# First-layer bias of a two-layer graph network as one bf16 product per batch

### Which function is being tuned?

```python
def layer0(X, adj, W, b):
    deg = jnp.clip(jnp.sum(adj, axis=1, keepdims=True) + 1.0, 1.0, None)
    h_neigh = (adj @ X + X) / deg
    z = jnp.concatenate([X, h_neigh], axis=1) @ W + b     # W 128x64, b 64
    out = jax.nn.relu(z)
    return out / jnp.maximum(jnp.linalg.norm(out, axis=1, keepdims=True), 1e-12)
def layer1(features, adj, W):
    neigh = adj @ features / (jnp.sum(adj, axis=1, keepdims=True) + 1.0)
    return jnp.concatenate([features, neigh], axis=-1) @ W.T
x = layernorm(x + layer0(x, adj, W0, b0))
x = layernorm(x + layer1(x, adj, W1))
```

### What does the change do?

The row of bias was added by four float32 products of one row (`ones_f` x `b0_sb`) per batch, each behind the product of its 64 columns. Now the bias is split once, on VectorE in row block 2, into three bf16 parts that sum to it, one on each of three partitions, and repeated four times to 256 columns. Each batch starts with one bf16 product of three rows and 256 columns, and the four float32 products of the weights add to it. Three transfers on ScalarE's queue bring the bias to three partitions in place of one, and TensorE's first wait for the weights covers them.

```diff
--- before.py
+++ after.py
@@ -158,7 +158,13 @@
         w1_raw = sb("w1_raw", [F, P], F32)
         w1_sb = sb("w1_sb", [P, F], F32)
         w2_sb = sb("w2_sb", [F, 2 * F], F32)
-        b0_sb = sb("b0_sb", [1, F], F32)
+        b0_sb = sb("b0_sb", [3, F], F32)
+        b0_rest = sb("b0_rest", [3, F], F32)
+        b0_sum = sb("b0_sum", [3, F], F32)
+        b0_one = sb("b0_one", [3, F], F32)
+        b0_part = sb("b0_part", [3, F], BF16)
+        b0_rows = sb("b0_rows", [3, BR, F], BF16)
+        ones_bf = sb("ones_bf", [3, P], BF16)
 
         x_in = xl[:, :, 0:F]
         acc = xl[:, :, F:2 * F]
@@ -189,6 +195,7 @@
         s_w1t = sem("s_w1t")
         s_w1 = sem("s_w1")
         s_w2 = sem("s_w2")
+        s_b0 = sem("s_b0")
         s_xhi = sem("s_xhi")
         s_xlo = sem("s_xlo")
         s_e = sem("s_e")
@@ -401,7 +408,14 @@
                 pe.wait_ge(s_catt, e + 1)
                 if e:
                     pe.wait_ge(s_acc, e)
-                dense_products(cat_t, w0_sb, True).then_inc(s_zps, 1)
+                if e == 0:
+                    pe.wait_ge(s_b0, 1)
+                nc.tensor.matmul(z_flat[:, 0:BR * F], ones_bf[:, :], b0_rows[:, :, :].rearrange("p k f -> p (k f)"),
+                                 start=True, stop=False)
+                for k in range(BR):
+                    last = nc.tensor.matmul(z_flat[:, k * F:(k + 1) * F], cat_t[:, k, :], w0_sb[:, :],
+                                            start=False, stop=(k == BR - 1))
+                last.then_inc(s_zps, 1)
 
             def transpose_h(e):
                 pe.wait_ge(s_hn, e + 1)
@@ -472,7 +486,7 @@
 
             pe.wait_ge(s_const, 1)
             pe.wait_ge(s_pow, 1)
-            pe.wait_ge(s_w, 48)
+            pe.wait_ge(s_w, 80)
             nc.tensor.transpose(c_ps[:, 0, 0:F], w1_raw[:, :], ident[0:F, 0:F])
             for i in range(2):
                 last = nc.tensor.transpose(c_ps[0:F, 1 + i, 0:F], w1_raw[:, i * F:(i + 1) * F], ident[0:F, 0:F])
@@ -528,7 +542,8 @@
         def _(act):
             act.dma_start(w0_sb[:, :], w0[:, :]).then_inc(s_w, 16)
             act.dma_start(w1_raw[:, :], w1[:, :]).then_inc(s_w, 16)
-            act.dma_start(b0_sb[0:1, :], b0.unsqueeze(0)).then_inc(s_w, 16)
+            for i in range(3):
+                act.dma_start(b0_sb[i:i + 1, :], b0.unsqueeze(0)).then_inc(s_w, 16)
 
             halves = [a_in[:, i, :].bitcast(U16).rearrange("p (b two) -> p b two", two=2)[:, :, 1]
                       for i in range(R)]
@@ -728,6 +743,20 @@
                 link(nc.vector.tensor_scalar(w2_sb[:, 0:F], w2_sb[:, 0:F], GS, None, ALU.mult))
                 nc.vector.tensor_scalar(w2_sb[:, F:2 * F], w2_sb[:, F:2 * F], 2 * GS / CS, None,
                                         ALU.mult).then_inc(s_w2, 1)
+
+            def bias():
+
+                link(nc.vector.memset(ones_bf[:, :], 1.0))
+                link(nc.vector.tensor_copy(b0_rest[:, :], b0_sb[:, :]))
+                link(nc.vector.memset(b0_sum[:, :], 0.0))
+                for i in range(3):
+                    link(nc.vector.tensor_copy(b0_part[:, :], b0_rest[:, :]))
+                    link(nc.vector.tensor_copy(b0_one[:, :], b0_part[:, :]))
+                    link(nc.vector.scalar_tensor_tensor(out=b0_sum[:, :], in0=b0_one[:, :], scalar=ident[0:3, i:i + 1],
+                                                        in1=b0_sum[:, :], op0=ALU.mult, op1=ALU.add))
+                    link(nc.vector.tensor_tensor(b0_rest[:, :], b0_rest[:, :], b0_one[:, :], ALU.subtract))
+                nc.vector.tensor_copy(b0_rows[:, :, :], b0_sum[:, :].unsqueeze(1).to_broadcast([3, BR, F])
+                                      ).then_inc(s_b0, 1)
 
             def compare(n, c):
                 t = n * NC + c
@@ -929,6 +958,8 @@
                     split_x(3)
                 if n == 1:
                     weights()
+                if n == 2:
+                    bias()
                 if 2 <= n < 6:
                     guard_x(n - 2)
                 if e >= 0 and k == 2:
```

### What did one profiled run look like?

The page is one execution under the profiler, slowest core; times in us unless marked ns, Lnnn a source line. Parts: engine busy times, 40 slices in busy tenths (PEclk is TensorE's granted clock), DMA queues, the critical chain, the costliest instruction groups (busy, mean ns, idle before and its releaser), DMA issues.

```text
span 792.3 us, 28217 instructions
## 1 busy us (share of the span) xinstructions
PE 697.7 (88%) x11285; PEld 638.3 (81%) x11285; DVE 709.1 (90%) x2687; ACT 621.0 (78%) x848; POOL 201.7 (25%) x302
## 2 busy tenths in 40 slices
PE   1477868888898889999999999999999999999992
PEld 0467757777787778888889989899999989889992
DVE  4699977989999999999999999989999989878894
ACT  4798887989898989898988889787878889740037
POOL 2262513535413133334222030201102020201024
PEclk9988896989999999999999999999999999999997
DMA  9999999999999999999999999999999999800004
GB/s 304 388 419 419 419 419 401 408 420 410 421 417 416 415 416 395 421 393 421 390 417 385 404 381 393 372 344 384 345 411 361 404 350 368 314 2 2 2 15 96
DMA packets 46121, 274.56 MB, mean 347 GB/s; under 512 B 12642, under 2 KB 12706, under 8 KB 13218
## 3 DMA queue, kind: packets, MB, share of 16 engines
q1 hardware_dynamic: 45184, 270.55, 86.3%
q0 software_dynamic: 576, 2.10, 0.7%
q10 hardware_dynamic: 226, 0.07, 0.0%
HBM read 270.60 MB, written 2.10 MB: 344 GB/s over the span
## 4 chain that ended last, share of the span: by engine, by line
PE 48%; DVE 29%; issue 8%; DMA 6%; POOL 5%; ACT 3%; ACTq 0%; DVEq 0%; POOLq 0%; SPq 0%
PE s_ps L360 22%; DVE e L737 10%; PE u_ps L378 7%; DVE t_sb L744 6%; PE p_ps L346 6%; DMA a_in<-in_adj 3%; POOL small L1088 3%; PE z_ps L396 3%; DMA xl<-in_x 3%; PE z_ps L393 3%; PE z_ps L417 2%; DVE u_sb L744 2%; PE u_ps L428 1%; PE p_ps L428 1%; DVE a_in L744 1%
## 5 line engine op out<-in xcount | busy, mean ns | idle before, releaser
L542 ACT ACTIVATE junk<-a_in 128x2048 uint8<-128x2048 uint16 x256 | 489.2, 1918 | 4.0 <-DMA a_in<-in_adj 4.0
L360 PE MATMUL s_ps<-xh,t_sb 128*128 128x129 f16 x4096 | 386.7, 250 | 18.6 <-DVE t_sb L744 15.5
L360 PEld LDWEIGHTS s_ps<-xh,t_sb 128*128 128x128 fp8e4 x4096 | 311.3, 102 | 48.4 <-DVE t_sb L744 19.4
L737 DVE TENSOR_SCALAR e<-a_in 128x2048 fp8e4<-128x2048 f32 x256 | 310.2, 1222 | 8.2 <-DMA a_in<-in_adj 7.7
L1096 POOL COPY store<-pk 128x32 uint32<-128x32 uint32 (+1 forms) x250 | 119.8, 521 | 313.2 <-ACT pk L551 313.2
L346 PE MATMUL p_ps<-pow_bf,e 128*128 128x16 bf16 x4096 | 142.5, 170 | 51.7 <-DVE e L737 48.8
L346 PEld LDWEIGHTS p_ps<-pow_bf,e 128*128 128x128 fp8e4 x4096 | 128.6, 97 | 68.8 <-DVE e L737 62.7
L744 DVE TENSOR_SCALAR t_sb<-pk 128x128 uint32<-128x128 uint32 x1024 | 150.8, 219 | 6.5 <-ACT pk L551 6.0
L1088 POOL TENSOR_TENSOR small<-small,minus_half 128x4 f32<-128x4 f32 x32 | 65.3, 2040 | 228.0 <-DVE small L798 176.4
L378 PE MATMUL u_ps<-xh,u_sb 128*128 128x128 f16 x1488 | 99.1, 218 | 0.0
L378 PEld LDWEIGHTS u_ps<-xh,u_sb 128*128 128x128 fp8e4 x1488 | 88.9, 97 | 1.2
(11 more groups left out here) (102 smaller groups left out, 512.6 us busy)
## 6 DMA issues: line engine op xcount, KB each, us to landing
a_in<-in_adj SPq DMA_DIRECT2D x256, 1024.0 KB, 8.9
xl<-in_x POOLq DMA_DIRECT2D x4, 512.0 KB, 15.8
out_h<-e SPq DMA_DIRECT2D x8, 256.0 KB, 2.6
w_sb<-in_L_gnn_W ACTq DMA_DIRECT2D x1, 32.0 KB
w_raw<-in_L_gnn_W ACTq DMA_DIRECT2D x1, 32.0 KB
b_sb<-in_L_gnn_b ACTq DMA_DIRECT2D x1, 0.2 KB
```

The costliest lines, as they stand in the source:

```text
L360: last = nc.tensor.matmul(s_ps[:, n % 2, at:GW], t_sb[:, b, :], xh[:, b, at:GW], start=(b == 0), stop=False)
L542: nc.scalar.activation(junk[:, t % 2, :], halves[t % R], ACT.Copy, scale=1.0 / 128, accum_out=half_sum[:, n, c:c + 1]).then_inc(s_half, 1)
L737: nc.vector.tensor_scalar(e8[:, c, :], a_in[:, t % R, :], 1.0, None, ALU.is_equal, saturate=False).then_inc(s_e, 1)
```

### What were the times without the change?

| what | before |
|---|---|
| median of 3 runs | 792.74 us |
| profiled execution, its own time / its span | 794.09 us / 792.3 us |
| PE / PEld busy | 697.7 us (88%) / 638.3 us (81%) |
| DVE busy | 709.1 us (90%) |
| ACT busy | 621.0 us (78%) |
| POOL busy | 201.7 us (25%) |
| DMA queue of the matrix, share of 16 engines | 86.3% |
| HBM read | 270.60 MB |
| TensorE clock granted, mean | 0.946 |

### What was predicted before the run?

The prediction took the matrix stream to bound the kernel early and TensorE late. Gains of 10.6 us late and 1 us early, less 1 us for VectorE, made 10.6 us: 782.1 us, range 778.0 to 788.0.

### What happened to the run time?

The kernel now needs 1.7% less time.

The changed kernel takes 779.06 us (778.61 to 779.42, four runs) against 792.62 us for the kernel before: ratio 0.9828, 95% interval 0.9812 to 0.9844, 13.6 us less. Its profiled execution took 778.6 us, with a span of 776.7 us. In a later comparison of five runs with 17 of the kernel before, it stood at 779.49 against 791.76 us, ratio 0.9851 (0.9829 to 0.9872), 12.3 us less.

A forecast was written before the change was run, and what follows sets the result against it.

The forecast's parts named there:

- seven batches between 400 us and the end of the stream and one in the tail: Late batches, where TensorE is full: each was to save 1.32 us, 8 x 1.32 = 10.6 us.
- 1 us for the eight before: Batches before 400 us: VectorE and ScalarE also stall for the dense result, but the stream is near its best; 1 us gained.
- the chain of waits: Whole kernel: the chain runs through nearly all bias products, 3% of the span, about 23 us for 16 batches.
- 10.6 us forecast for eight late batches: TensorE from 400 us on, tail included: 8 batches at a net 1.32 us each.
- what a bias product cost: TensorE's dense step: each old bias product holds it for 0.36 us, 1.44 us per batch removed.
- 0.12 was forecast: TensorE, start of each batch: the one added product of 256 bf16 columns takes 0.12 us.
- its way to the other side: Late stream: VectorE or DMA takes over, only the tail's 1.3 us won, VectorE's 3 us lost: 794.5 us; slower had 0.05.
- VectorE's 16 operations: Row block 2: small chained operations on the bias take about 3 us, partly covered by the ring of six buffers; 1 us charged.

The follow-up runs named there:

- the lengthened one: Kernel before with its bias products over 128 rows, plus five float32 128-row products per batch adding a tile of zeros: 789.95 us, ratio 0.9981.

### Why was the prediction right, and where a term of it was off?

**The main cause.** From about 400 us on TensorE is the limit (99.18 of 100 us busy from 400 to 500 us before the change), and eight of the 16 batches have their dense step there: the products of a batch with the first layer's weights and bias. The change shortened that step from 2.85 to 1.15 us. With the shorter step in those eight batches alone the kernel took 780.73 us, 10.0 us less; in the first eight alone it took 790.10 us, 0.65 us less; and a kernel without any one-row product, but with a dense step of 2.90 us, took 789.95 us, 10.5 us more than the changed kernel. The changed kernel took 779.49 us beside it, 12.3 us under the kernel before, so 10.5 of these 12.3 us are the length of the step. The other 1.8 us, interval 0.5 to 2.5 us by the ratio, came with the long step free of one-row products.

**Right: where the gain lies.** The prediction counted seven batches between 400 us and the end of the stream and one in the tail, and 1 us for the eight before. The kernels with the new product in the late or the early half alone gave 10.0 and 0.65 us. That the chain of waits passed through the bias products of nearly all batches did not make the early ones worth anything at the end; the stream was near its best rate there (420 GB/s from 60 to 100 us before the change, 418 with it). That 10.0 us lie so close to the 10.6 us forecast for eight late batches is luck in part: each batch saved more than the forecast had, and less of it was paid out, as the next paragraphs show.

**Off: what a bias product cost.** The prediction took 0.36 us for each, from its start to the next, 1.44 us a batch, and left the products of the weights as long as they were. They held TensorE for 0.36 us each as well, and now take 0.23. The reason was shown by giving the bias product 128 rows, most of them zero, in the same place: each of the eight then took 0.22 us, and the kernel 780.62 us. A product of one row count behind one of another costs 0.13 us more, and the kernel before had that change eight times in a batch. The new product takes 0.21 us where 0.12 was forecast, as it has such a change too, and the product ahead of it gets 0.09 us longer by another. In sum a batch got 1.70 - 0.09 = 1.61 us shorter, not 1.32; times eight that is 12.9 and not 10.6 us. These 2.3 us are most of the distance from the 782.1 us forecast to the 779.06 us measured, but the sum does not close by them alone: two more terms come in, one to either side.

**Left out: the clock.** Behind six of its eight late dense steps the kernel before ran 3.4 us at the lower level of the clock in its profiled execution, and the changed kernel behind none. All that the kernel with the long step of 128-row products won, 1.8 us, can be put to that, but its interval is wide. The kernel with 128-row bias products and no lengthening agrees: 8 x 1.06 + 1.8 = 10.3 us, and 10.1 measured.

**Left out: how soon VectorE takes over.** 12.9 us for the dense steps and 1.8 us for the clock would be 14.7 us; with the late half alone 10.0 were measured, and 12.3 to 13.6 with the whole change. The last 0.55 us of the stretch brought 2.2 us, not 8 x 0.55 = 4.4. TensorE's waits for VectorE between 400 and 690 us rose from 0.8 to 6.2 us, and VectorE is busy 96.65 of 100 us from 500 to 600 us. That VectorE takes the rest is read from these waits; no run made VectorE's late work lighter to show it. The prediction had it as its way to the other side, that VectorE or the matrix stream takes over as soon as TensorE is relieved and nothing but 1.3 us is won; it came, but only for the end of the gain, and not from the stream.

**VectorE's 16 operations.** Forecast at about 3 us, of which 1 us would be felt. They took 3.8 us, and no cost of them is seen later: with them and the old early dense steps a kernel took batch 7's result at 370.09 us, and a kernel without them and with a step as long at 370.17 us.

What stays open: the profiled changed kernel had a lead of 3.7 us at 409 us, while the early half alone gave 0.65 us in ten runs. Part of that lead is the trace it is measured against, an execution of 794.09 us where the medians of the kernel before lie 1.5 to 3.3 us lower; how much is not known. And whether the two measurements of the whole, 13.6 and 12.3 us, differ by more than the scatter of the kernel before (its medians were 790.75, 791.76 and 792.62 us) cannot be told. That the falls of the clock come from the one-row products rests on four kernels without them that had none late, one profiled execution of each, and on the mean granted clock of the lengthened one (0.964 to 0.971 in twelve runs, 0.944 to 0.960 in 17 of the kernel before); a kernel with a single one-row product per batch had none either. What in those products does it is not shown.

### What carries over to other kernels?

Cost a small product by the start of the next, and then ask what its neighbours cost without it: here each one-row product also made the 128-row product beside it 0.13 us longer, and padding it with rows of zeros was already worth 10.1 of 12.3 us. Merging such products into one ahead of the others did as much here in float32 (10.9 us) as in bf16, within the scatter. Count a saving only in the stretch where its engine is full, and look at the next engine, here at 92% busy, which may take the last part of it.

### What did the runs show of the hardware?

- Instructions of float32 products of one row count, with 64 or 128 columns, follow each other after 0.11 us at the full clock. At a change of row count (128 to 1, 1 to 128) the two starts are 0.20 us apart and the next two 0.16 us. A product of 128 rows ahead of one of 3 rows holds TensorE for 0.15 us in place of 0.06. The weight load at such a change is recorded only with the product it serves, and not ahead of it: the load starts at 545.20 us and the product at 545.21.

```profile
545.20 0.29 PEld L396 LDWEIGHTS z_ps<-b_sb,ones_f 1*128 1x128 f32 x2
```

- A weight load of one row took 181 to 184 ns (least and median), of 128 rows 186 to 189 ns, each of 128 float32 columns, in the kernel before. The Trainium skill, page "TensorE: Matmul & The Clock Gate", section "LDWEIGHTS (loading the stationary operand)", says that the time goes by the columns and not by the rows; the trace agrees on that. Its estimate for 128 columns is 107 ns; the recorded loads are longer, and the 0.11 us from one product to the next is near it.
- TensorE can be counted as busy without a gap and still get the lower clock: 4.00 of 4.00 us from 634 to 638 us with one-row products, then 0.57 granted; with a step of 128-row products as long, from 631.7 to 634.6 us, it stayed at 1.00. The Trainium skill, page "TensorE: Matmul & The Clock Gate", section "What's actually happening", says that the clock is set by how busy the engine has been; the busy time of the profile does not show the difference between these two.
- A product of 128 rows, 127 of them zeros, is faster in such a place than one of one row: 0.22 against 0.36 us.
